# First and last slots of a five-stage layer pipeline in orders of their own, with the weight preparation in pieces

## The diff under test

The five first slots and the last ones are written out for every engine in orders of their own, as `first_slots` and `last_slots`; the slots between run a `slot` function with the order of before and fewer waits. The weight halves are made one piece at a time (`high_weights(c)`, `low_weights(c)`, and the output weights by themselves), each with a semaphore of its own load. The value weights are made in two pieces into two banks of the query/key/value groups in place of the transposes' banks. Small preparation sums get a bank of those groups too, and some waits inside preparation functions move to their users.

```diff
-            def value_0_weights():
-                pe.wait_ge(out_loaded, 16 * N_LOADS[1])
-                for c in range(ND):
-                    for f in range(NF):
...
-                        mm = pe.matmul(tp[:, c, 0:D], stage_v[:, f, c * P:(c + 1) * P], w,
-                                       start=f == 0, stop=f == NF - 1)
-                mm.then_inc(vo_made, 1)
-                pe.wait_ge(vo_kept, 1)
+            def value_0_weights(c):
+                if c == 0:
+                    pe.wait_ge(out_loaded, 16 * N_LOADS[1])
+                for f in range(NF):
...
+                    mm = pe.matmul(qkv_ps[1 + c][:, 0:D], stage_v[:, f, c * P:(c + 1) * P], w,
+                                   start=f == 0, stop=f == NF - 1)
                 mm.then_inc(vo_made, 1)
...
@@ TensorE
+            def first_slots():
+                gains()
+                pe.wait_ge(ln_rows[0], 1)
+                transposes(XN, ln_T[0])
+                sim_sums()
+                pe.wait_ge(scanned, 1)
+                pe.wait_ge(head_ready, 1)
+                project()
+                pe.wait_ge(squares_summed, 1)
+                sum_squares()
+                router_weights()
+                value_0_weights(0)
...
+                pe.wait_ge(hgT_kept[0], 1)
+                up(0)
+                value_0_weights(1)
+                pe.wait_ge(squares_summed, 2)
+                sum_squares()
+                pe.wait_ge(ln_rows[2], 1)
+                pe.wait_ge(ms_ready, 2)
+                transposes(XN, ln_T[2])
+                project()
+                pe.wait_ge(xlT_ready, 1)
+                pe.wait_ge(x1_ready, 2)
+                pe.wait_ge(vo_kept, 1)
+                value_of_key_0()
+                pe.wait_ge(dl_ready, 1)
+                pe.wait_ge(weights_ready, 3)
+                pe.wait_ge(vo_kept, 1)
+                qkv_group(0, 1)
...
@@ VectorE
+            def low_weights(c):
+                dve.wait_ge(w_high, c + 1)
+                dve.scalar_tensor_tensor(W_LO[:, :, c * F:(c + 1) * F], stage_qkv[c], W_SCALE,
+                                         W_HI[:, :, c * F:(c + 1) * F], ALU.mult, ALU.subtract
+                                         ).then_inc(weights_ready, 1)
...
+            def first_slots():
+                head_statistics(0)
+                head_weights()
+                gain_weights()
+                ffn_weights()
+                dve.wait_ge(ln_T[0], 1)
+                scan()
+                low_weights(0)
...
+                add_attn_a(0, X[0])
...
+                low_weights(1)
...
+                scan()
+                low_weights(2)
+                dve.wait_ge(ffn_done[0], 1)
+                add_ffn(X[0], 0)
+                dve.wait_ge(ffn_added[0], 1)
+                statistics(X[0], 2)
...
+                add_value_0(R[0])
+                low_out_weights()
...
@@ TensorE, and likewise on every engine
-            run_slots(slot, gains)
+            first_slots()
+            for t in range(FIRST_SLOT, END_SLOT):
+                slot(t)
+            last_slots()
```

More of the change, by code:

```diff
@@ L40, in token_mixer_stack @@
     NB = T // P
-    assert S == 4 and x.shape[2] == D and NB % 2 == 0
+    assert S == 4 and x.shape[2] == D and NB > 5
     ctx = ExitStack()
@@ L154, in token_mixer_stack @@
         ffn_ready = sem("ffn_ready")
-        w_staged = sem("w_staged")
+        w_staged = [sem(f"w_staged{c}") for c in range(3)]
         temp_clamped = sem("temp_clamped")
@@ L255, in token_mixer_stack @@
         QKV_BANK = (0, 0, 1, 0, 2, 1, 2, 1, 2, 0, 2, 1, 0, 0, 1, 0, 1, 2, 1, 2)
[L258 to L286, removed]
+        FIRST_SLOT, END_SLOT = 5, NB - 1
         block = ctx.enter_context(nc.Block())
@@ L308, in store @@
                              X3[:, :, :]).then_inc(stored, 16)
-            load(0, 0)
+            load(0)
             for loads, done in ((head_loads, head_loaded), (ffn_loads, ffn_loaded), (out_loads, out_loaded)):
@@ L314, in _, with slot, last_slots @@
             for c in range(3):
[L315 to L328, removed]
+                sp.dma_start(stage_qkv[c], w_qkvT[:, :, c * F:(c + 1) * F]).then_inc(w_staged[c], 16)
+            def first_slots():
+                load(1)
+                sp.wait_ge(res_scaled, 1)
+                load(2)
+                sp.wait_ge(res_scaled, 2)
+                load(3)
+                sp.wait_ge(res_scaled, 3)
+                load(4)
+                sp.wait_ge(ffn_added[1], 1)
+                store(0)
+            def slot(t):
+                b = t
+                sp.wait_ge(res_scaled, b - 1)
+                load(b)
+                b = t - 4
+                sp.wait_ge(ffn_added[1], b + 1)
+                store(b)
+            def last_slots():
+                sp.wait_ge(res_scaled, 14)
+                load(15)
+                sp.wait_ge(ffn_added[1], 12)
+                store(11)
+                sp.wait_ge(ffn_added[1], 13)
+                store(12)
+                sp.wait_ge(ffn_added[1], 14)
+                store(13)
+                sp.wait_ge(ffn_added[1], 15)
+                store(14)
+                sp.wait_ge(ffn_added[1], 16)
+                store(15)
+            first_slots()
+            for t in range(FIRST_SLOT, END_SLOT):
+                slot(t)
+            last_slots()
             sp.wait_ge(stored, 16 * NB)
@@ L336, in gains @@
                 pe.wait_ge(qk_multiplied, 1)
-                pe.matmul(acc[:, 0, 0:ND], head_ones, qk_prod[:, :], start=True, stop=True
+                pe.matmul(gain_ps, head_ones, qk_prod[:, :], start=True, stop=True
                           ).then_inc(gain_summed, 1)
-                pe.wait_ge(head_ready, 1)
             def sim_sums():
@@ L343, in sim_sums @@
                 pe.wait_ge(sim_squared, 1)
-                pe.matmul(acc[0:PROJ, 0, 8:8 + NE], ones[0:PROJ, 0:PROJ], SIM2[:, :], start=True,
-                          stop=True).then_inc(sim_summed, 1)
-                pe.wait_ge(sim_norm2, 1)
+                pe.matmul(sim_ps, ones[0:PROJ, 0:PROJ], SIM2[:, :], start=True, stop=True
+                          ).then_inc(sim_summed, 1)
             def router_weights():
@@ new lines, in slot @@
+            def slot(t):
+                b = t - 2
+                qkv_group(b, 15)
+                b = t - 1
+                pe.wait_ge(hgT_kept[0], b + 1)
+                up(0)
+                b = t - 2
+                qkv_group(b, 14)
+                b = t
+                pe.wait_ge(ln_rows[0], b + 1)
+                transposes(XN, ln_T[0])
+                b = t - 3
+                pe.wait_ge(ffn_added[0], b + 3)
+                out_project(0)
+                b = t - 2
+                pe.wait_ge(qkv_kept[8], b + 1)
+                qkv_group(b, 10)
+                b = t - 3
+                out_project(1)
+                pe.wait_ge(pv_added[1], NSTEP * b + 4)
+                pe.wait_ge(scanned, b + 4)
+                o_transposes(1, 3)
+                out_project(2)
+                b = t - 1
+                pe.wait_ge(oT_kept[1], NSTEP * b - 4)
+                transposes(XN, ln_T[2])
+                b = t - 3
+                out_project(3)
+                b = t - 2
+                qkv_group(b, 13)
+                qkv_group(b, 16)
+                pe.wait_ge(pv_added[0], NSTEP * b + 1)
+                pe.wait_ge(xlT_ready, b + 2)
+                o_transposes(0, 0)
+                b = t
+                pe.wait_ge(x3_ready, b - 2)
+                project()
+                pe.wait_ge(squares_summed, b + 1)
+                pe.wait_ge(oT_kept[0], NSTEP * b - 7)
+                sum_squares()
+                b = t - 2
+                qkv_group(b, 19)
+                b = t - 3
+                pe.wait_ge(ln_rows[3], b + 1)
+                pe.wait_ge(ms_ready, b + 4)
+                transposes(XN3, ln_T[3])
+                b = t - 1
+                pe.wait_ge(dl_ready, b + 1)
+                qkv_group(b, 1)
+                b = t - 2
+                qkv_group(b, 18)
+                b = t - 3
+                pe.wait_ge(xT_ready[1], b + 1)
+                rest(1)
+                b = t - 2
+                pe.wait_ge(qkv_kept[19], b + 1)
+                qkv_group(b, 17)
+                pe.wait_ge(rest_kept[1], b)
+                o_transposes(0, 1)
+                b = t - 1
+                pe.wait_ge(qkv_kept[1], b + 1)
+                qkv_group(b, 0)
+                pe.wait_ge(qkv_kept[18], b)
+                qkv_group(b, 2)
+                b = t - 2
+                pe.wait_ge(pv_added[0], NSTEP * b + 3)
+                o_transposes(0, 2)
+                b = t - 3
+                pe.wait_ge(x1_ready, b + 4)
+                base(1)
+                b = t - 1
+                pe.wait_ge(xl_ready, b + 1)
+                pe.wait_ge(qkv_kept[17], b)
+                qkv_group(b, 4)
+                pe.wait_ge(qkv_kept[0], b + 1)
+                qkv_group(b, 3)
+                b = t - 3
```

(368 more changed lines are left out.)

2410 lines of the change are left out of this document (1831 added, 579 removed).

## The program it belongs to

```python
def attn_a(x):            # decaying sum along the sequence, per head of 16 features
    def step(S, v_t):
        S = lam[None, :, None, None] * S + kh[None, :, :, None] * v_t[:, :, None, :]
        return S, jnp.einsum('hd,bhdv->bhv', qh, S)
    ...
    o = o * rsqrt(mean(o * o) + EPS) * norm_weight
    return o @ o_w.T

def ffn(x):               # dense product plus the best of 4 low-rank experts (ranks 1, 2, 4, 8)
    base = einsum('bcd,od->bco', x, W)
    proj = l2norm(x @ Wp.T + bp);  lw = softmax(proj @ simn * scale)
    ret = where(arange(E) == argmax(lw), lw, 0)
    return base + sum(ret[..., None] * stack(low_rank), axis=2)

def attn_b(x):            # 16 heads of 64; the keys are the 4 sequences at the same token
    x_in = layer_norm(x) * ln_w + ln_b
    q, k, v = split(x_in @ w_qkv.T)
    scores = einsum('ibnd,jbnd->ijbn', q, k) / 16
    out = einsum('ijbn,jbnd->ibnd', softmax(scores, axis=1), v)
    return x + out @ w_out.T

x = x + attn_a(layernorm(x));  x = x + ffn(layernorm(x))
x = x + attn_b(layernorm(x));  x = x + ffn(layernorm(x))
```

## Where the time went without the edit

| | kernel before |
|---|---|
| median of 3 runs | 1103.57 us |
| profiled execution | 1098.26 us (span 1096.3 us) |
| TensorE (PE) busy | 1001.8 us, 91% |
| VectorE (DVE) busy | 874.9 us, 80% |
| GpSimd (POOL) busy | 866.2 us, 79% |
| ScalarE (ACT) busy | 580.5 us, 53% |
| share of PE in the chain that ended last | 87% |

### Profiler output for the unedited kernel

The page is one execution under the profiler, slowest core; times in us unless marked ns, Lnnn a source line. Parts: engine busy times, 40 slices in busy tenths (PEclk is TensorE's granted clock), DMA queues, the critical chain, the costliest instruction groups (busy, mean ns, idle before and its releaser), DMA issues.

```text
span 1096.3 us, 19535 instructions
## 1 busy us (share of the span) xinstructions
PE 1001.8 (91%) x7274; PEld 725.2 (66%) x7274; DVE 874.9 (80%) x1650; ACT 580.5 (53%) x1417; POOL 866.2 (79%) x970
## 2 busy tenths in 40 slices
PE   2358799999999999999999999999999999989873
PEld 2344567676777767676777777676867677656662
DVE  3356989898979888898989798888989897977711
ACT  1345456557464746555574647565564746462412
POOL 1224889889898989899898989898998989787752
PEclk9769899999999999999999999999999999999986
DMA  7000000000000000001000000000010000000000
GB/s 262 1 0 20 20 1 16 25 1 21 21 20 21 21 20 21 20 4 37 1 21 20 20 21 20 21 21 20 2 40 1 21 20 1 21 1 20 1 20 19
DMA packets 20071, 24.14 MB, mean 22 GB/s; under 512 B 1693, under 2 KB 18698, under 8 KB 19850
## 3 DMA queue, kind: packets, MB, share of 16 engines
q1 hardware_dynamic: 19978, 22.91, 6.4%
HBM read 14.52 MB, written 8.39 MB: 21 GB/s over the span
## 4 chain that ended last, share of the span: by engine, by line
PE 87%; DVE 5%; ACT 4%; POOL 3%; issue 1%; DMA 0%; SPq 0%; POOLq 0%; DVEq 0%; ACTq 0%
PE qkv_ps L377 36%; PE acc L453 15%; PE tp L445 10%; PE acc L429 7%; PE tp L386 5%; PE acc L401 5%; PE tp L411 3%; PE acc L437 1%; PE acc L460 1%; PE tp L393 1%; PE tp L364 1%; ACT junk_rows L660 1%; PE tp L418 1%; DVE QK L1302 1%; ACT FFN L667 1%
## 5 line engine op out<-in xcount | busy, mean ns | idle before, releaser
L945 POOL TENSOR_TENSOR PV<-V,PR 128x1536 f32<-128x1536 f32 x128 | 352.8, 2762 | 24.2 <-DVE PR L1326 24.2
L1302 DVE TENSOR_TENSOR QK<-K,qkv_ps 128x1536 f32<-128x1536 f32 x128 | 219.5, 1744 | 35.4 <-PE qkv_ps L377 30.9
L1309 DVE TENSOR_REDUCE SC<-QK 128x24 f32<-128x1536 f32 x128 | 221.0, 1739 | 0.0
L953 POOL TENSOR_TENSOR PV<-PV 128x512 f32<-128x512 f32 x128 | 162.3, 1273 | 4.7
L377 PE MATMUL qkv_ps<-W_HI,DHI 128*128 128x512 f16 x384 | 146.8, 382 | 2.4 <-DVE QK L1302 1.2
L377 PE MATMUL qkv_ps<-W_HI,DLO 128*128 128x512 f16 x384 | 146.8, 382 | 0.0
L377 PE MATMUL qkv_ps<-W_LO,DHI 128*128 128x512 f16 x384 | 146.6, 382 | 0.0
L453 PE MATMUL acc<-W_OUT_HI,OT_HI 128*128 128x256 f16 x512 | 139.7, 273 | 0.1
L453 PE MATMUL acc<-W_OUT_HI,OT_LO 128*128 128x256 f16 x512 | 139.6, 273 | 0.0
L453 PE MATMUL acc<-W_OUT_LO,OT_HI 128*128 128x256 f16 x512 | 139.6, 273 | 0.0
L445 PE MATMUL tp<-identity,PV 128*128 128x128 f32 x1024 | 133.8, 277 | 3.9 <-POOL PV L953 3.9
(11 more groups left out here) (150 smaller groups left out, 2293.7 us busy)
## 6 DMA issues: line engine op xcount, KB each, us to landing
X<-in_x SPq DMA_DIRECT2D x16, 512.0 KB, 3.8
out_x<-X SPq DMA_DIRECT2D x16, 512.0 KB, 2.9
PV<-in_w_qkvT SPq DMA_DIRECT2D x3, 1024.0 KB, 11.8
FFN<-in_w_v SPq DMA_DIRECT2D x1, 1024.0 KB, 5.1
V<-in_w_outT SPq DMA_DIRECT2D x1, 768.0 KB, 6.9
W_FFN<-in_w_ffnT SPq DMA_DIRECT2D x1, 335.0 KB, 3.5
WO_A<-in_o_wT SPq DMA_DIRECT2D x1, 256.0 KB, 2.8
V<-in_w_outT SPq DMA_DIRECT2D x1, 256.0 KB, 7.8
```

The lines of the kernel that those rows point to most:

```text
L945: pool.tensor_tensor(PV[:, i, :, :].rearrange("p j (g d) -> p j g d", g=HH), V[h][:, :, :].rearrange("p j (g d) -> p j g d", g=HH), PR[h][ ...
L953: pool.tensor_tensor(PV[:, i, 1, :], PV[:, i, 1, :], PV[:, i, 2, :], ALU.add).then_inc(pv_added[h], 1)
L1302: dve.tensor_tensor(QK[i % 2][:, :, :], K[h][:, :, :], qkv_ps[QKV_BANK[g]][:, None, :].broadcast_to([P, NKEY, FH]), ALU.mult).then_inc(qkv ...
L1309: summed[i % 2] = mark(dve.tensor_reduce(SC[h][:, i, 1:4, :], QK[i % 2][:, :, :].rearrange("p j (g d) -> p j g d", g=HH), AX.X, ALU.add))
```

## Measured

Change in run time: -2.3%.

The changed kernel takes 1076.24 us (median of 4 runs, 1074.57 to 1077.19) against 1101.62 us for the kernel before (with one more run beside it, 4 in all): a ratio of 0.9768, 95% interval 0.9738 to 0.9798. The prediction was 1081.6 us with a range of 1066 to 1096, and held. The profiled execution has a span of 1073.9 us, 22.4 us shorter than before. TensorE's busy time is nearly the same (1003.1 against 1001.8 us), so its idle time fell from 94.5 to 1073.9 - 1003.1 = 70.8 us.

The account below looks back on a forecast made before the run. The prediction took TensorE to bound the middle, so that only the ends could gain: 1103.6 - 16 (start) - 6 (end) = 1081.6 us, with a range of 1066 to 1096 us.

Parts of the forecast that it names:

- TensorE bounds the middle, only the ends can move: Middle of the run: TensorE is busy all 27 us of a 27 us stretch, so time moves only at the ends.
- 16 us at the start: Start, up to the first query/key/value matmul: most of 21.2 us leaves the chain, about 6 come back, 16 us counted gained.
- VectorE's 8.9 us of low halves: Start, ahead of VectorE's scan: low weight halves made in one piece, 57.33 to 66.20 us, counted among the work leaving the chain.
- The term of the value weights, 9.3 us: Start, after the next block's scan: TensorE makes the value weights, 9.3 us, counted among the work leaving the chain.
- About 6 us come back: Start: about 6 us return because project and the value of key 0 now stand ahead of the first matmul group.
- what stays: Start: block 0's own normalization, transposes and differences remain on the chain; no separate size given.
- VectorE as the limit for a while: Start: VectorE, with the first block's eight products and sums to do, becomes the limit for a while; no separate size.
- 6 us at the end: End, ahead of the last chain: 6 us of idle time can go, from 9.9 us and what lies before 1050 us.
- The last 28 us: After the last output projection: a serial chain of 28 us that no order shortens.
- The way to the other side: First five and last four slots: fixed orders lose about 4 us each, 1118 us; chance of slower by over 0.5%: 0.05.

## Review

### Why the prediction was right

**The main cause.** In the first slots the kernel made its weights, which no block needed yet, between steps that block 0 waited for. With the weight preparation alone moved into idle time, and every other order left as before, the kernel took 1082.22 us against 1101.44 us (ratio 0.9821, interval 0.9806 to 0.9837). The add of attention result and residual of block 7, in the middle of the run, came 18.1 us earlier than in the kernel before; in the changed kernel it comes 21.1 us earlier. By these traces, one of each kernel, the orders of the other work at the start make the remaining 3 us, and the end about 1 us. The times show the two together (the changed kernel's ratio is 0.9768, interval 0.9738 to 0.9798), but not each by itself.

**TensorE bounds the middle, only the ends can move: right.** Both kernels take 60.5 us per block there, and in the changed kernel TensorE is busy for 200 of 200 us from 400 to 600 us.

**16 us at the start: too little; 21.1 us were gained.** The sum was about the stretch from block 0's statistics to the first query/key/value matmul: 21.2 us were to leave it and 6 to come back, 15.2, counted as 16. It came out as summed: before took 86.87 - 55.17 = 31.7 us and the changed kernel 68.37 - 51.73 = 16.6 us, 15.1 us less. What the sum left out lies on both sides of it. Block 0 reaches its statistics 55.17 - 51.73 = 3.4 us earlier: VectorE begins with that block's first statistics (4.73 us in place of 10.16 us) and puts the setting up of small weights behind them. And 21.1 - 18.5 = 2.6 us more are won between the first group and block 7's add. Of these, 1.9 us are there with the weight preparation alone moved (517.2 us from the first group to that add, in place of 519.1), so they do not come from new orders. 1.3 us of them are won within 11 us of the first group, where the same work runs in the same order at another granted clock, before at 0.83 and with the preparation moved at 1.00:

```profile
86.87:96.87 10.00, 9.31 (x37) 3.77 (x38) 6.62 (x21) 6.74 (x16) 5.63 (x7) 0.83 0.19 55
```

```profile
70.66:80.66 10.00, 9.31 (x43) 4.12 (x44) 7.89 (x22) 7.10 (x17) 5.64 (x7) 1.00 0.17 55
```

In the kernel before, matmuls of 128x512 start every 0.43 us from 87.5 to 88.4 us and from 89.7 to 90.5 us (granted clock 0.50, the level of 1.2 GHz), and every 0.22 us from 91 us on (1.00, 2.4 GHz). What makes the other 1.3 of the 2.6 us stays open.

**The terms inside it were not what they seemed.** The prediction took VectorE's 8.9 us of low halves as a term that leaves the chain. With the low halves alone moved behind the scan, the kernel gained 1.7 us (1097.64 against 1099.31), because ScalarE's high halves, 53.1 to 60.4 us, held the next block's scan nearly as long: the rows whose transposes the scan reads are made behind them. The scan started at 64.4 us in place of 66.1. With high and low halves both moved it gained 5.4 us (less than it could, since two of the halves then held up GpSimd's router steps), and with the value weights moved as well 14.5 us (1084.78). The term of the value weights, 9.3 us, agrees with that step: 1093.89 - 1084.78 = 9.1 us. The chain named one of two paths to the scan, and the sum was right since the change moved both.

**About 6 us come back: right in size, wrong in the reason.** The reason given was that attn_a's product (project) and the value of key 0 now stand ahead of the first query/key/value group. The product stood there in the kernel before as well. In the changed kernel the group still waits for the second block's add behind the product and for the value of key 0, but that costs only 2.2 us: the last operand (the differences' low half) is ready at 64.58 + 1.64 = 66.2 us and the group starts at 68.4 us. The larger part is block 0's own normalization and transposes, which the prediction named as what stays. In the changed kernel they lie on the chain from 53.97 to 60.26 us, 6.3 us; in the kernel before their scales and rows ran beside the low halves and the scan, from 57.5 to 66.5 us, where TensorE's value weights still stood ahead of the group; the rows, for one:

```profile
64.41 2.07 ACT L715 ACTIVATE XN<-X,NR,RS 128x256 f32<-128x256 f32 x4 [2.12 <-PE tp L386]
```

About 2 us are saved against that, since the steps from the transposes to the operand are shorter.

**VectorE as the limit for a while: not shown.** It is busy for 26.96 of 28 us from 82 to 110 us, but TensorE is busy for 27.07 us of the same stretch.

**6 us at the end: wrong, about 1 us.** The step that failed counted 6 us of TensorE's idle time ahead of the last chain (9.9 us of the 25 us from 1050 us, and what lies before) as free to go. From 800 us to the add behind the last projection the kernel before and, from 21.1 us earlier, the changed one (busy us of TensorE first):

```profile
800.00:1068.36 268.36, 252.60 (x1880) 183.24 (x1877) 205.66 (x357) 129.09 (x323) 217.64 (x233) 0.97 0.04 13
```

```profile
778.90:1045.98 267.08, 253.29 (x1879) 183.99 (x1876) 208.06 (x358) 127.55 (x323) 217.86 (x233) 0.98 0.04 13
```

TensorE's idle time there fell only from 15.8 to 13.8 us. TensorE's waits from 800 us (before) and 780 us (changed) to the end show that they changed their kind (us in total, times, longest us):

```profile
PE tp L386 <- ACT FFN L667: 14.6, 3, 7.7
PE tp L418 <- POOL hg L940: 7.5, 2, 3.8
PE tp L445 <- POOL PV L953: 3.9, 1, 3.9
PE tp L411 <- DVE XTL L1247: 3.6, 2, 2.4
PE acc L437 <- ACT hgT L701: 0.7, 1, 0.7
```

```profile
PE tp L381 <- ACT FFN L1181: 9.5, 2, 7.7
PE tp L406 <- DVE XTL L2541: 6.4, 3, 2.4
PE tp L413 <- POOL hg L1914: 4.2, 2, 2.6
PE acc L432 <- ACT hgT L1215: 2.1, 3, 0.7
PE tp L440 <- ACT hgT L1215: 1.3, 1, 1.3
```

The waits for weighted values (PV, 3.9 us) are gone and those for normalized rows (rows L386 and L381) are 5.1 us shorter, those for the router's gates (hg) 3.3 us; but the new order waits 2.8 us more for the low half of the transposed rows (XTL), 2.7 us more for the transposed gates (hgT), and 3.7 us in six short waits that the kernel before had not. Which of these set the end, no run shows. With the order of before put back at the end, the kernel took 1077.07 us in place of 1076.24 us. The last 28 us stayed 27.9 us, as forecast.

**That the total came near is luck: two errors met.** By the traces the start was 5 us too small (21.1 for 16) and the end 5 us too large (1.3 for 6), so that 22 us were forecast and the span is 22.4 us shorter. The 5.4 us that are left between 1081.6 and 1076.24 us come from where the sum set out: from the median of 1103.6 us, while its terms were read from an execution of 1098.26 us, and 1098.26 - 22 = 1076.3 us.

**The way to the other side did not come about as a loss.** It was that the fixed orders make engines stand for things that come late, 1118 us. One of the waits it named is there: VectorE stands from 16.4 to 23.2 us for the first weight half, whose load and high half come late, ahead of block 0's first add. That add came 3.6 us earlier than before (26.7 against 30.3 us), while the scan ahead of it had been 4.6 us earlier (13.3 against 17.9 us).

### What to carry to other kernels

In a pipeline whose middle is full, look at the milestones of one block after another in both traces: a lead that is constant through the middle tells at once what each end gave (here 21.1 and 1.3 us). Work that no block needs yet belongs where every engine that it uses is idle; before pricing such a move from the chain of waits, ask for the second-longest path to the same step, since moving one of two nearly equal holders gains only their difference (here 1.7 us in place of 8.9). Work that ran beside what is moved away comes onto the chain in its place (here 6.3 us of normalization). An idle stretch of one engine is not free if the filling stops another: put long two-operand VectorE work where GpSimd has no short chain running.

### What the runs showed of the hardware

GpSimd stood still while VectorE made low weight halves (one instruction for each, with two inputs). A GpSimd step on 128x4 elements took 1.03 us and one on 128x16 elements 1.68 us while VectorE ran a half, each ending less than 0.1 us after the half; with the halves elsewhere they took 0.23 and 0.22 us. In the kernel before, the scale step ahead of block 0's attention rows took 3.58 us while the halves ran, and 1.67 us in the changed kernel, where none runs beside it. With the halves that ran beside the short GpSimd steps of block 0's router moved behind the scan, the kernel was 2.8 us faster (1082.22 against 1085.05 us).

The Trainium skill, page "SBUF — State Buffer", section "SBUF: two separate sides", says that VectorE and GpSimd share a pair of ports as an exclusive lock, which a VectorE instruction with two inputs in SBUF, if it starts first, holds for its whole length against a GpSimd instruction that reads SBUF. The halves have two such inputs (staged weight and high half), and the traces here agree: the small steps end with the half (at 48.26 us behind 48.17, at 52.64 behind 52.57), they don't merely run slower beside it.
